# Part of an edge-gate product computed in the first layer and read back from DRAM in the second

## The edit

Of the ten steps of each layer-1 body, steps 2, 4, 7 and 9 (124 of 313) no longer multiply the edge features with Wg. Their product is made in layer 0, one step per group, on TensorE into bank 3, copied to SBUF by VectorE and stored in DRAM (256 KB a step); in layer 1 it is loaded into one of four slots and added where the bank was read before. The features of these steps are loaded a second time for it in layer 0 (64 KB a step) and split on VectorE. Separately, in layer 1 a group's features are loaded once, on 64 partitions, where they were loaded twice, on 128; the low halves are written from partitions 0 to 63 to 64 to 127. The split of the weights moves from loop position 8 to 2.

```diff
+SPILLED = (2, 4, 7, 9)
...
+    z_dram = nc.dram_tensor("edge_gates", [SPILLS, P, WIDE * D], F32, kind="Internal").ap()
...
-        edge_f = sb("edge_f", [P, 2, GE])
+            e0_f = sb0("e0_f", [DE, WIDE * P])
+            e0_r = sb0("e0_r", [P, WIDE * P], F32R)
+            z0_s = sb0("z0_s", [P, WIDE * D])
+        edge_f = sb("edge_f", [DE, 2, GE])
...
+        z_s = sb("z_s", [P, len(SPILLED), WIDE * D])
...
+        def spill_at(g, lag):
+
+            return None if static(g) and not 0 <= g - lag < SPILLS else g - lag
...
+            def load_spilled(s):
+                if static(s) and s == 0:
+                    sp.wait_ge(floats_ready, 2)
+                    sp.wait_ge(iota_ready, 1)
+                else:
+                    sp.wait_ge(e0_split, s)
+                sp.dma_start(e0_f[:, :], edge_spilled_T[:, bass.ds(s * WIDE * P, WIDE * P)]).then_inc(e0_in, 16)
+
+            def store_gates(s):
+                sp.wait_ge(z0_kept, s + 1)
+                sp.dma_start(z_dram[bass.ds(s, 1), :, :].rearrange("o p d -> (o p) d"),
+                             z0_s[:, :]).then_inc(z0_out, 16)
+
+            def load0(q, g, i):
+                if not (static(g) and g >= G):
+                    load_src0(q, g, i)
+                if (s := spill_at(g, RING0 + 2)) is not None:
+                    store_gates(s)
+                if (s := spill_at(g, RING0)) is not None:
+                    load_spilled(s)
...
-                for half in range(2):
-                    sp.dma_start(edge_f[half * DE:(half + 1) * DE, q, :],
-                                 edge_T[:, bass.ds(g * GE, GE)]).then_inc(edge_in[q], 16)
+                sp.dma_start(edge_f[:, q, :], edge_T[:, bass.ds(g * GE, GE)]).then_inc(edge_in[q], 16)
...
+            def load_gates(j, it):
+
+                if not (static(it) and it == 0):
+                    sp.wait_ge(pre_ready, PER * it + SPILLED[j] + 1 - PER)
+                sp.dma_start(z_s[:, j, :], z_dram[bass.ds(len(SPILLED) * it + j, 1), :, :].rearrange(
+                    "o p d -> (o p) d")).then_inc(z_in[j], 16)
...
                 for four in range(QUAD):
                     load_edges(four, it)
+                    load_gates(four, it)
...
-                act.activation(edge_r[:, q, :], edge_f[:, q, :], ACT.Copy).then_inc(edge_hi, 1)
+                act.activation(edge_r[0:DE, q, :], edge_f[:, q, :], ACT.Copy).then_inc(edge_hi, 1)
...
+            def spilled_gates(s):
+
+                if static(s) and s == 0:
+                    pe.wait_ge(split_w, 4)
+                pe.wait_ge(e0_split, s + 1)
+                if not (static(s) and s == 0):
+                    pe.wait_ge(z0_kept, s)
+                for j in range(WIDE):
+                    lhs = e0_r[:, j * P:(j + 1) * P]
+                    to = bank[3][:, j * D:(j + 1) * D]
+                    pe.matmul(to, lhs, we_hi[:, D:2 * D], start=True, stop=False)
+                    last = pe.matmul(to, lhs, we_lo[:, D:2 * D], start=False, stop=True)
+                last.then_inc(z0_ready, 1)
...
                 def time(u, i):
+                    if (s := spill_at(PERIOD * i + u, 2)) is not None:
+                        spilled_gates(s)
                     if at := group0_at(u, i):
...
-                    for j in range(width):
+                    for j in range(0 if spilled(u, ten) else width):
                         lhs = pair[:, (at + j) * P:(at + j + 1) * P]
...
+                        if u == 2 and static(i) and i == 0:
+                            split_weights()
...
-                        if u == 8 and static(i) and i == 0:
-                            split_weights()
+                        spill(PERIOD * i + u)
...
+            def spill(g):
+
+                if (s := spill_at(g, 2)) is not None:
+                    dve.wait_ge(z0_ready, s + 1)
+                    if not (static(s) and s == 0):
+                        dve.wait_ge(z0_out, 16 * s)
+                    dve.tensor_copy(z0_s[:, :], bank[3][:, :]).then_inc(z0_kept, 1)
+                if (s := spill_at(g, 1)) is not None:
+                    dve.wait_ge(e0_in, 16 * (s + 1))
+                    dve.tensor_copy(e0_r[0:DE, :], e0_f[:, :]).then_inc(e0_hi, 1)
+                    dve.wait_ge(e0_hi, s + 1)
+                    dve.tensor_tensor(e0_r[DE:P, :], e0_f[:, :], e0_r[0:DE, :].bitcast(F32),
+                                      ALU.subtract).then_inc(e0_split, 1)
...
-                dve.tensor_tensor(edge_r[DE:P, q, at], edge_f[DE:P, q, at], edge_r[DE:P, q, at].bitcast(F32),
+                dve.tensor_tensor(edge_r[DE:P, q, at], edge_f[:, q, at], edge_r[0:DE, q, at].bitcast(F32),
                                   ALU.subtract).then_inc(edge_split, 1)
...
-                        dve.wait_ge(z_ready, u + 1)
                         gates = rows[:, slots, D:2 * D]
-                        dve.tensor_tensor(gates, by_edge(2, u, ten), gates, ALU.add).then_inc(pre_ready, 1)
+                        if spilled(u, ten):
+                            j = SPILLED.index(ten)
+                            dve.wait_ge(z_in[j], 16 * (it + 1))
+                            z = z_s[:, j, :].rearrange("p (j d) -> p j d", d=D)
+                        else:
+                            dve.wait_ge(z_ready, u + 1)
+                            z = by_edge(2, u, ten)
+                        dve.tensor_tensor(gates, z, gates, ALU.add).then_inc(pre_ready, 1)
```

More of the change, by code:

```diff
@@ L24, with build @@
 EPS = 1e-5
-def build(nc, x, xT, src, dst, etype, edge_T, basis, comp, loop_w, bias0,
+SPILLED = (2, 4, 7, 9)
+def build(nc, x, xT, src, dst, etype, edge_T, edge_spilled_T, basis, comp, loop_w, bias0,
           W1, b1, W2, b2, Wg, bg, gamma, beta, out):
@@ L43, in build @@
     KB = C * NB
+    SPILLS = len(SPILLED) * QUADS
+    assert SPILLS == G - 1
     assert G % QUAD == 1 and NT * NODE_TILE == N and 2 * DE == P and KB == 8
@@ L188, in build @@
             sem(s) for s in ("fstd_ready", "frstd_ready", "fshift_ready", "out_normed"))
+        e0_in, e0_hi, e0_split = sem("e0_in"), sem("e0_hi"), sem("e0_split")
+        z0_ready, z0_kept, z0_out = sem("z0_ready"), sem("z0_kept"), sem("z0_out")
+        z_in = [sem(f"z_in{j}") for j in range(len(SPILLED))]
         passed = sem("passed")
@@ L306, in quad_at, with spilled @@
             return None
+        def spilled(u, ten):
+            return ten in SPILLED and not (static(u) and u >= PER * QUADS)
+        def spill_at(g, lag):
+            return None if static(g) and not 0 <= g - lag < SPILLS else g - lag
         def width_of(u):
@@ L355, in load_src0 @@
                 sp.dma_start(src_slot[:, q, :], src[g, :, :]).then_inc(src0_in[q], 16)
-            rounds(sp, RING0, load_src0)
+            def load_spilled(s):
[16 more added lines that the diff above has]
+                    load_spilled(s)
+            for g in range(2 * RING0):
+                load0(g % RING0, g, g // RING0)
+            with sp.Fori(2, G // RING0) as i:
+                for q in range(RING0):
+                    load0(q, RING0 * i + q, i)
+            for g in range(G, SPILLS + RING0 + 2):
+                load0(g % RING0, g, g // RING0)
             sp.wait_ge(layer0_summed, 1)
@@ L379, in _ @@
                 load_edges(four, 0)
-            sp.wait_ge(xb_out, 16 * NT)
+                if four == 0:
+                    sp.wait_ge(z0_out, 16 * SPILLS)
+                    sp.wait_ge(xb_out, 16 * NT)
+                load_gates(four, 0)
             with sp.Fori(1, NT + 1) as it:
@@ L530, in split_hi @@
                 g, q = QUAD * it + four, four % 2
-                act.wait_ge(edge_in[q], 32 * (2 * it + four // 2 + 1))
+                act.wait_ge(edge_in[q], 16 * (2 * it + four // 2 + 1))
                 if not (static(g) and g < 2):
                     act.wait_ge(z_ready, PER * it + chunk_of((four - 1) * GROUP - 1) + 1)
-                act.activation(edge_r[:, q, :], edge_f[:, q, :], ACT.Copy).then_inc(edge_hi, 1)
+                act.activation(edge_r[0:DE, q, :], edge_f[:, q, :], ACT.Copy).then_inc(edge_hi, 1)
             split_hi(0, 0)
@@ L744, in whole, with alone @@
                     table(n)
+                def alone(q, g, i):
+                    if (s := spill_at(g, 2)) is not None:
+                        spilled_gates(s)
+                    group(q, g, i)
                 if windows == 1:
@@ L748, in layer0 @@
                 else:
-                    rounds(pe, RING0, group)
+                    rounds(pe, RING0, alone)
+                    spilled_gates(SPILLS - 1)
                     whole(0)
@@ L807, in edge_products @@
                         for part in (we_hi, we_lo):
-                            pe.matmul(bank[ten % 2][:, c * 2 * P:(c * 2 + width) * P], part[:, c * P:(c + 1) * P], edges,
-                                      start=(c == 0 and part is we_hi), stop=False, skip_group_check=True)
-                    for j in range(width):
```

(12 more changed lines are left out.)

## The computation

```
# layer 0
agg = segment_sum(H[src, etypes], dst)          # H = x W_r, W_r = sum_b comp[r,b] basis[b]
x = layernorm(x + agg + x @ loop_weight + bias_param)
# layer 1
ei = concatenate([x[src], edge_attr])           # 256 + 64 columns
core = maximum(ei @ W1 + b1, 0) @ W2 + b2
gate = sigmoid(ei @ Wg + bg)
x = layernorm(x + (x + segment_sum(gate * core, dst)))
x = x * gamma + beta                            # of the inner layernorm
```

## Where the time went without the edit

| part of the page | before |
|---|---|
| TensorE matmuls busy | 1538.6 us, 85% |
| VectorE busy | 1153.8 us, 63% |
| ScalarE busy | 757.0 us, 42% |
| GpSimd busy | 1221.9 us, 67% |
| gathers of layer 0, L406, 625 | 619.7 us busy, 992 ns each; idle before them 193.6 us, of it issue 189.9 |
| gathers of layer 1, L421, 625 | 599.2 us busy, 959 ns each; idle before them 367.8 us |
| traffic | 307.35 MB, mean 169 GB/s |
| chain that ended last | GpSimd L406 33%, TensorE 53% |

### Profiler output for the unedited kernel

How to read it: one execution, slowest core, us unless ns; L and a number is a source line. 1 busy time by engine, 2 the same in 40 slices (tenths; PEclk the granted TensorE clock), 3 DMA queues, 4 the chain that set the end, 5 groups by cost and what they waited for, 6 DMA issues and landing times.

```text
span 1820.0 us, 38028 instructions
## 1 busy us (share of the span) xinstructions
PE 1538.6 (85%) x12004; PEld 1421.2 (78%) x12004; DVE 1153.8 (63%) x2503; ACT 757.0 (42%) x1307; POOL 1221.9 (67%) x1257
## 2 busy tenths in 40 slices
PE   4777677667767766877999999999999999999996
PEld 4666566566666655665999999999999999999995
DVE  5444344434434343343878787878888888888885
ACT  3000000000000000003666666667778777777775
POOL 7777777777777777773766666666666666666661
PEclk8688789888868888887999999999999999999998
DMA  5344344344434433444887777777777777777771
GB/s 165 102 116 116 111 116 117 109 114 120 116 112 116 116 112 113 117 118 135 251 228 219 221 221 223 219 222 221 226 224 224 222 223 217 216 220 222 217 222 56
DMA packets 155531, 307.35 MB, mean 169 GB/s; under 512 B 66257, under 2 KB 76702, under 8 KB 155458
## 3 DMA queue, kind: packets, MB, share of 16 engines
q0 software_dynamic: 80000, 245.84, 46.8%
q1 hardware_dynamic: 59032, 44.85, 9.7%
q10 hardware_dynamic: 16426, 15.82, 3.0%
HBM read 296.15 MB, written 10.24 MB: 168 GB/s over the span
## 4 chain that ended last, share of the span: by engine, by line
PE 53%; POOL 33%; issue 12%; DMA 1%; POOLq 0%; DVE 0%; ACT 0%; SPq 0%; DVEq 0%; ACTq 0%
POOL x_rows L406 33%; PE bank L808 8%; PE bank L839 8%; PE bank L841 8%; PE bank L840 8%; PE bank L825 8%; PE bank L780 4%; PE bank L813 4%; PE bank L814 4%; POOL rows L421 1%; PE bank L790 0%; DMA rows<-node_table,src_slot 0%; PE bank L709 0%; DMA node_table<-table_s 0%; PE bank L699 0%
## 5 line engine op out<-in xcount | busy, mean ns | idle before, releaser
L421 POOL DMA_INDIRECT rows<-node_table,src_slot x625 | 599.2, 959 | 367.8 <-issue 155.4
L406 POOL DMA_INDIRECT x_rows<-in_x,src_slot x625 | 619.7, 992 | 193.6 <-issue 189.9
L709 PE MATMUL bank<-whot,x_rows 128*128 128x128 f32 x2500 | 414.8, 339 | 245.2 <-DMA x_rows<-in_x,src_slot 230.1
L709 PEld LDWEIGHTS bank<-whot,x_rows 128*128 128x128 f32 x2500 | 394.0, 249 | 283.6 <-issue 178.3
L839 PE MATMUL bank<-w_hi,h_hi 128*128 128x256 f32 x1250 | 348.5, 279 | 1.4 <-ACT bank L601 1.4
L841 PE MATMUL bank<-w_hi,h_lo 128*128 128x256 f32 x1250 | 346.9, 278 | 0.0
L840 PE MATMUL bank<-w_lo,h_hi 128*128 128x256 f32 x1250 | 346.6, 277 | 0.0
L587 ACT ACTIVATE h_hi<-bank 128x512 fp32r<-128x512 f32 x313 | 186.3, 595 | 217.8 <-PE bank L825 217.6
L1007 DVE TENSOR_TENSOR sumT<-sumT,bank 128x256 f32 x125 | 52.8, 422 | 348.0 <-PE bank L709 331.4
L1195 DVE TENSOR_TENSOR msg<-rows,bank 128x512 f32<-128x512 f32 x313 | 212.3, 678 | 60.1 <-PE bank L780 54.3
L1211 DVE SCALAR_TENSOR_TENSOR h_lo<-bank,h_hi 128x512 fp32r<-128x512 f32 x313 | 214.6, 686 | 40.2 <-ACT h_hi L587 37.9
(11 more groups left out here) (99 smaller groups left out, 1866.3 us busy)
## 6 DMA issues: line engine op xcount, KB each, us to landing
edge_f<-in_edge_T SPq DMA_DIRECT2D x250, 160.0 KB
x_rows<-in_x,src_slot POOLq DMA_INDIRECT x625, 2.8
rows<-node_table,src_slot POOLq DMA_INDIRECT x625, 4.0
node_table<-table_s ACTq DMA_DIRECT2D x20, 250.0 KB
src_slot<-in_src SPq DMA_DIRECT2D x250, 2.5 KB, 2.9
xT_s<-in_xT ACTq DMA_DIRECT2D x20, 125.0 KB, 2.8
x_beta_rows<-xb_s ACTq DMA_DIRECT2D x20, 125.0 KB
f_xb<-x_beta_rows SPq DMA_DIRECT2D x20, 125.0 KB
```

What stands on the lines that cost most here:

```text
L406: pool.indirect_dma_start(out=x_rows[:, q * GROUP + j, :], out_offset=None, in_=x, in_offset=bass.IndirectOffsetOnAxis(ap=src_slot[:, q, j ...
L421: pool.indirect_dma_start(out=rows[:, at, :], out_offset=None, in_=h_table, in_offset=bass.IndirectOffsetOnAxis(ap=src_slot[:, four, j:j + ...
L709: last = pe.matmul(bank[5 + slot][:, c * NB * WIN:(c + 1) * NB * WIN], x_rows[:, q * GROUP + j, c * P:(c + 1) * P], whot[:, slot, j, :, :] ...
```

## Measured

Faster: a run takes 1.0% less time than it did.

The changed kernel takes 1796.34 us (median of 4, 1794.09 to 1798.9) against 1816.14 us; the ratio is 0.9895 with a 95% interval of 0.9881 to 0.9909. That is faster by 19.8 us, 1.1%, where 40 us were forecast.

A forecast was written before the change was run, and what follows sets the result against it. TensorE was taken to bound layer 1 and GpSimd's issue of gathers layer 0. 1816 us less 43 gained in layer 1 plus 3 in layer 0 gives 1776 us, 8 in 10 between 1758 and 1801.

The forecast's parts named there:

- What bounds the kernel: Layer 1: TensorE, busy without a gap at full clock; layer 0: GpSimd's issue of gathers, 619.7 us busy and 189.9 us of issue.
- The saving per step, 0.46 us: Layer 1: four products take 0.46 us of a 2.73 us step; leaving them out in 124 steps spares TensorE 57 us.
- three quarters of the gain arrive, 43 us: Layer 1: of TensorE's 57 us, 43 us arrive; the rest goes to waits, with only two banks between TensorE and VectorE.
- VectorE's busy share: Layer 1: VectorE needs 2.58 us of a mean step that falls from 3.03 to 2.85 us, so 85% goes to 90%.
- the sums, put at one block of about 3 us: Layer 1: a body's sums are one block; between them TensorE would run steps of 2.73 and 2.27 us, which gives waits.
- DMA: right that it does not bind: Layer 1: 32.5 MB added, 20.5 MB dropped, share from 78% to about 87%; gathers expected in time with 20 slots.
- Layer 0: 3 us forecast: Layer 0: added TensorE and VectorE work falls into idle time; GpSimd has four groups of slack; 3 us for the stage's ends.
- handshakes: Layer 0: the spill's in-order handshakes delay release of gather slots 0.5 us a group, 62 us, giving about 1835 us; slower 0.08.

## Looking back

### Why the prediction had the right direction and twice the size

The kernel became 19.8 us faster (1.1%), where 40 us were forecast.

**The main cause of what was measured.** Taking the gate products out of 124 steps spares TensorE 57 us in layer 1, where it sets the pace; about 26 us of that turn into new waits for VectorE and ScalarE, 30 us arrive, and layer 0 with the new work takes some 5 to 10 us longer. The waits are shown by taking them away. (A body of layer 1 has ten positions, one per step; a spilled step is one whose gate products are made in layer 0.) With VectorE's loading of four window bases into registers moved from position 6 to position 1 of the body the kernel took 1780.8 us instead of 1796.3; with step 5 spilled instead of step 4 it took 1787.1 us; with both 1773.7 us, 2.25% below the kernel before, and layer 1 was 52 us shorter. (The kernel before took 1814.3 us beside these three runs and 1816.1 us beside the changed kernel.)

**What bounds the kernel: right.** TensorE in layer 1, GpSimd's gathers in layer 0. The saving per step, 0.46 us, was right too: spilled steps last 2.28 us without a wait instead of 2.73.

**Step that failed: "three quarters of the gain arrive, 43 us".** It was 30 us of 57. That is 13 of the 20 us that the forecast was off; the rest is layer 0, below. The forecast named VectorE and the two banks, but sized the loss by VectorE's busy share (85%, going to 90%; it went from 84 to 86% between 900 and 1700 us). Two things do not show in a mean busy share. First, the loading of the four bases holds VectorE for 1.12 us at one position of each body, in register work that counts as idle, "issue". Positions 6 to 8 take VectorE 9.2 us, where TensorE needs 7.35 us with two spilled steps among them; before it was 9.3 against 8.26 us, which the two banks absorbed. The difference cost 0.6 us in 30 of 31 bodies, 18 us. The same move in the kernel before gained nothing (1817.5 us against 1814.3), so it is the pace of the changed kernel that exposes the loads. Second, ScalarE, which the forecast did not weigh at all (151 of 200 us busy before): in the 18 bodies with output work (the norm of finished node tiles) two table loads of 1.28 us put its seed of the second product behind, and with step 4 shortened TensorE waits 0.45 us for it, 8 us in all. With step 5 shortened instead the wait was gone. A smaller slip: the sums, put at one block of about 3 us, take TensorE 2.4 us (position 1 lasts 5.2 us, a plain step 2.8).

**DMA: right that it does not bind.** The share in layer 1 rose only from 0.78 to 0.81 (87% were forecast), with 242 GB/s against 224. Gathers landed in time. With 24 GB/s more, the features loaded on 128 partitions again, the kernel took 1795.6 us, no change. That part of the change, the load on 64 partitions, is worth nothing here beside the waits; in a kernel with all gate products still in layer 1 it went with a layer 1 that was 4 us shorter in one trace, nearly all of it in the bodies with output work.

**Layer 0: 3 us forecast, about 5 us in the traces and 10 by the medians.** The first turn of rows comes at 848.2 and 845.6 us in two traces without this work and at 849.5 to 856.8 us in six with it, 852.1 on average: 5.2 us later. By the medians it is more: layer 1 is 30.2 us shorter in the traces and the kernel 19.8 us faster, which leaves 10 us. With the work of layer 0 alone the kernel took 1817.6 us against 1814.0, while its layer 1 was 4 us shorter, which leaves 8. The time is not in handshakes, which the forecast named as the way to the other side: apart from the one wait for the node table at the end of the stage (29.0 us, 27.8 before), GpSimd's waits for anything but its own issue stayed below 5 us in the changed kernel. Of the 5.2 us, 4.0 are in the gathers themselves (619.7 and 617.7 us busy in the two traces without the work, 621.0 to 625.4 in the six with it) and the rest lies between the last gather and the first turn of rows. Of about 540 gathers between 100 and 800 us, 78 took over 1.0 us before and 109 after, where most take 0.95. None of them ran without a VectorE instruction beside it (0 of 184 such before, 0 of 92 after). Where just one VectorE instruction ran beside a gather, it matters which: beside the multiply of the one-hot matrix, which has two inputs in SBUF, 50 of 69 gathers took over 1.0 us before and 21 of 31 after; beside the addition to the running sums, which has one input in PSUM, 0 of 52 and 0 of 41, and beside the new copy from PSUM 0 of 21. The new subtraction of the split, with two inputs in SBUF, never ran alone beside one; with others beside it 0.29 were over. The Trainium skill, "SBUF — State Buffer", section "SBUF: two separate sides", states a port pair that VectorE and GpSimd share and that a VectorE instruction with two SBUF inputs may hold against a GpSimd operation that reads SBUF; the counts agree with that in kind. No run took such an instruction away, so this mechanism is argued and not shown.

**What stays open.** Layer 1 is well accounted for: 57 - 26 = 31 us against 30.2 in the traces, and it was as long in a second trace with the same steps and waits (941.4 us) and, before the change, in a second one (971.7). Layer 0 is not. The profiled execution of the kernel before, 1821.9 us, was 6 us slower than its median and that of the changed kernel 2 us faster, which is why they differ by 27.7 us and the medians by 19.8 (16.5 to 21.6 by the interval); it makes the 5 us of the traces too small rather than too large. On the other side, the kernel before with only its base loads moved had the same layer 0 and as long a layer 1, and still took 3 us more. The executions of one kernel differ by 2 to 12 us. So of layer 0's 5 to 10 us about 4 are seen in the gathers of the traces, and the others are not located.

### What to carry to other kernels

When work is taken from the engine that sets the pace, look at the others position by position over one loop body, not by their busy share: sum what each must do in the stretch between two releases, with idle time marked "issue" counted in, because register work holds an engine without showing as its work, and because a mean share does not say where in the body a block such as two table loads falls. Where the buffers allow only one or two steps of running ahead, choose which steps to lighten by where the other engines have slack. A control helps: the same repair in the old kernel, where it must bring nothing, tells a cost that was always there from one that the change exposed.

### What the runs showed of the hardware

- Bringing four values from SBUF into VectorE's registers took one load of 0.34 us and then 0.28 us for each value, of register arithmetic and an assertion. The engine stood idle 1.12 us for it, shown behind "issue" and in no busy figure. Moved to where TensorE gave it slack this cost nothing in 12 bodies; in 16 others it delayed the statistics behind it by 0.9 us.
- TensorE kept a granted clock of 1.00 in layer 1 also with gaps of 0.5 us in each body.
- A DMA share of 0.90 (266 GB/s) in layer 1 delayed nothing that TensorE waited for.
- GpSimd's indirect gathers of 0.95 us were stretched to over 1.0 us only beside VectorE's work: 71 of 100 with the multiply of two SBUF inputs alone beside them, 0 of 114 with an instruction that reads PSUM.
- TensorE's pace in layer 1 is not constant: twelve 256-column products take 1.365 us at some positions and 1.41 at others (before, positions 5, 7 and 9). With 20 GB/s less traffic it is 1.38 at the latter in bodies with output work and still 1.41 in those without. Why was not tried.
